# A graph layer's adjacency counts with a base per tile of 128 edges (24 nodes) in place of a base per pair of tiles (48 nodes)

## The chip, the cores and the metric

One core of one Trainium2 chip. The time is that of one execution on the device in microseconds. The kernel before was run three times.

## What is computed

Two layers of a graph network over 1250 nodes with 512 features and 20000 edges, sorted by their destination:

```
h  = relu(layernorm(x))
m  = mish(mish([h[src], h[dst], edge_attr] @ W1 + b1) @ W2 + b2)      # one row per edge
agg = segment_sum(m, dst)
u  = mish([h, agg] @ W3 + b3);  x = x + layernorm(h + u @ W4 + b4)
h  = relu(layernorm(x))
neigh = segment_sum(h[src], dst) / max(degree, 1)
x  = x + layernorm(h @ Ws.T + neigh @ Wn.T + bias)
```

Layer norms have gains and offsets where the reference gives them. The second layer needs, per pair of nodes, how many edges run from one to the other: the adjacency counts. The kernel gets them while it works through the edges for the first layer.

## The kernel before, in words

**Phases.** Up to about 100 us the kernel normalizes the nodes and forms three tables (h @ W1a, h @ W1b and the first half of the W3 product), ten tiles of 128 nodes. Then come the edges, 158 tiles of 128, worked through as 79 pairs of tiles (`PAIRS`), up to about 850 us. Then the node stage (`nodes2_all`) and the neighbour product with the adjacency (`nodes4`), up to 1051 us.

**One pair of edge tiles.** GpSimd gathers the rows of both tables for each tile's ends (L588, and L599 with an addition in the DMA). Row `src` of table a carries 128 float16 numbers more: the one-hot row of `src % 128`. TensorE adds the edge attributes' product and transposes the gathered rows (`z1`, L1574 to L1578). ScalarE and VectorE apply mish to it: ScalarE an exponential (`e1`, L739), VectorE a cap (`cap1`, L1024), ScalarE three more (L743, L747, L751), VectorE the product (`tail1`, L1037) and the split into a high part (`h1_high`, L1048) and a low part (`h1_low`, L1055). TensorE multiplies with W2 in three passes (`z2`: L1595, and L1600, which waits for the low part). VectorE adds the bias (`z2_bias`, L1064); ScalarE (L757 to L769) and VectorE (`cap2`, L1028; `tail2`, L1071) apply mish again. TensorE sums the messages by destination with one-hots of 48 nodes (`sums`, L1616), and VectorE adds the 48 columns x 4 to `aggT` at the pair's base (`add`, L1102).

**The adjacency counts.** The destinations of a pair lie within 48 nodes (`W`) from the pair's base, its smallest destination. For each tile VectorE makes a one-hot of the key `(src // 128) * 48 + dst - base`, 480 columns (`KEYS`) in float16 (`key_hots`, L1088). TensorE multiplies each tile's 128 one-hot rows of `src % 128` with it and accumulates both tiles in bank 7 of PSUM (`adj`, L1629 to L1639). VectorE adds the 10 x 48 numbers to `adjT` at the pair's base (`add_adj`, L1104 to L1110). Both additions read the base into a register first (`base_of`, L1092), by the engine's queue, for an address known only at run time.

**What sets the order.** Each engine's program is written out by hand, with semaphores between them. In the loop VectorE's `step(m, c)` (L1129) goes: cap1(c+1), h1_low(c), cap2(c-1), add(c-3), add_adj(c+1), hots(c-1) (L1081, the 48-column one-hots), key_hots(c+3), ea_split(c+3) (L1017, L1019), tail1(c+1), h1_high(c+1), z2_bias(c), tail2(c-1). TensorE's goes: z2(c), sums(c-2), adj(c+2), z1(c+2). ScalarE's goes: e1(c+1), e2(c-1) (L757), the other three of c+1, the other three of c-1. GpSimd begins a pair's gathers when z1 of the pair two before is done (L627).

**The preparation.** `constants()` (L940) reduces the destinations of each pair to its smallest and largest (L943 to L949), SP sends these to DRAM and reads them back, the smallest to all partitions (L467 to L472). L989 to L1010 form flags (does every pair fit into 48 nodes, are bases in order), the relative destinations and the keys. The largest flag is read into a register by VectorE and TensorE (L1464, L1801); below 48 they take the path described, otherwise one that goes over every window of nodes.

## Time and profile before

| | |
|---|---|
| times of three runs | 1052.78, 1055.56, 1056.67 us (median 1055.56) |
| the profiled execution's own time | 1053.13 us |
| span of its profile | 1051.3 us, mean granted clock 0.994 |
| TensorE busy | 1019.9 us (97%), weight loads 891.0 (85%) |
| VectorE busy | 901.2 us (86%) |
| ScalarE busy | 740.3 us (70%) |
| GpSimd busy | 515.6 us (49%) |

In the profile PE is TensorE's matmuls, PEld its weight loads, DVE VectorE, ACT ScalarE, POOL GpSimd, SP the engine that issues most DMAs; a q behind a name is the engine's queue, which handles waits, register operations and loads by itself. Matmul ends are modelled, and one matmul's record overlaps the next. On VectorE too, a record reaches into the next one's by some 0.08 us, so distances from start to start tell what an operation costs in a row of them.

### The profile page before, as it was taken

How to read it: one execution, taken by the hardware profiler on the slowest of the kernel's cores; microseconds unless marked ns; L12 is line 12 of the kernel's file. 1: busy time of each engine (PE TensorE's matmuls, PEld its weight loads, DVE VectorE, ACT ScalarE, POOL GpSimd, SP SyncE). 2: the span in 40 equal slices, each digit the busy share in tenths (PEclk: the TensorE clock that was granted, in tenths of full speed). 3: DMA queues.
4: the chain of work that ended last, by engine and by line, in shares of the span. 5: the costliest groups of instructions: out<-in, count | busy, mean ns of one | idle time of the engine just before them, and what ended most of it. 6: DMA issues, size and time to landing. Idle time of an engine off the chain costs nothing. (4 is left out here: it accounts for less than half of the span.)

```text
span 1051.3 us, 19157 instructions
## 1 busy us (share of the span) xinstructions
PE 1019.9 (97%) x6042; PEld 891.0 (85%) x6042; DVE 901.2 (86%) x1648; ACT 740.3 (70%) x820; POOL 515.6 (49%) x396
## 2 busy tenths in 40 slices
PE   6899899999999999999999999999999999999997
PEld 5679788888888888888888888888888888887885
DVE  6634999999999999999999999999999987776365
ACT  1412688888888888888888888888888884453221
POOL 0304866666666666666666666666666320111010
PEclk9999999999999999999999999999999999999999
DMA  8674566566666656666566566666566594863364
GB/s 282 175 246 117 131 140 132 131 134 130 135 136 129 134 129 136 131 131 133 127 139 129 127 132 136 133 129 134 129 139 143 142 194 107 152 125 64 55 180 127
DMA packets 87455, 146.00 MB, mean 139 GB/s; under 512 B 25522, under 2 KB 36482, under 8 KB 87426
## 3 DMA queue, kind: packets, MB, share of 16 engines
q0 software_dynamic: 39712, 95.90, 44.8%
q1 hardware_dynamic: 47714, 49.72, 16.9%
q8 instruction: 17, 0.28, 0.1%
q14 instruction: 12, 0.10, 0.0%
HBM read 129.92 MB, written 15.66 MB: 138 GB/s over the span
## 5 line engine op out<-in xcount | busy, mean ns | idle before, releaser
L599 POOL DMA_INDIRECT ga<-tab_b,idx_ab x158 | 263.7, 1669 | 156.9 <-DMA ga<-tab_a,idx_ab 129.8
L588 POOL DMA_INDIRECT ga<-tab_a,idx_ab x158 | 203.0, 1285 | 123.8 <-PE psum L1578 77.5
L1595 PE MATMUL psum<-w_hi,h_hi 128*128 128x512 f32 x632 | 254.5, 403 | 1.4 <-DVE h_hi L1048 1.3
L1595 PE MATMUL psum<-w_lo,h_hi 128*128 128x512 f32 x632 | 247.9, 392 | 0.0
L1616 PEld LDWEIGHTS psum<-onehot,r 128*128 128x128 f32 x1264 | 153.8, 192 | 7.4 <-issue 1.4
L1600 PE MATMUL psum<-w_hi,h_lo 128*128 128x512 f32 x632 | 156.5, 390 | 0.1
L1616 PE MATMUL psum<-onehot,r 128*128 128x48 f32 x1264 | 149.3, 272 | 1.3 <-DVE aggT L1102 1.3
L739 ACT ACTIVATE r<-psum 128x1024 f32<-128x1024 f32 x79 | 81.2, 1028 | 97.0 <-PE psum L1578 97.0
L1595 PEld LDWEIGHTS psum<-w_hi,h_hi 128*128 128x128 f32 x632 | 118.9, 188 | 25.1 <-DVE h_hi L1048 1.7
L1600 PEld LDWEIGHTS psum<-w_hi,h_lo 128*128 128x128 f32 x632 | 118.4, 188 | 25.5 <-DVE h_lo L1055 0.9
L1595 PEld LDWEIGHTS psum<-w_lo,h_hi 128*128 128x128 f32 x632 | 119.1, 188 | 23.3
L1574 PE MATMUL psum<-ea_st,w1c_hi 128*128 128x256 f32 x316 | 121.5, 385 | 2.7 <-DMA ga<-tab_b,idx_ab 1.5
L1578 PE MATMUL psum<-ident,ga 128*128 128x128 f32 x632 | 120.8, 273 | 0.0
L1037 DVE SCALAR_TENSOR_TENSOR h1f<-r,psum 128x512 f32<-128x512 f32 x158 | 101.5, 684 | 3.5 <-ACT r L751 1.2
L1071 DVE SCALAR_TENSOR_TENSOR r<-r,zb 128x512 f32<-128x512 f32 x158 | 101.5, 683 | 1.3 <-ACT r L769 1.1
L1055 DVE TENSOR_TENSOR h_lo<-h1f,h_hi 128x1024 fp32r<-128x1024 f32 x79 | 96.2, 1218 | 0.2 <-DVE aggT L1102 0.2
L1064 DVE TENSOR_TENSOR zb<-psum,b2b 128x1024 f32<-128x1024 f32 x79 | 96.1, 1217 | 0.0
L1575 PE MATMUL psum<-ea_st,w1c_lo 128*128 128x256 f32 x316 | 89.8, 284 | 0.0
L743 ACT ACTIVATE r<-r 128x1024 f32<-128x1024 f32 x79 | 83.3, 1054 | 4.1 <-DVE r L1024 3.7
L747 ACT ACTIVATE r<-r 128x1024 f32<-128x1024 f32 x79 | 83.9, 1062 | 2.5
L769 ACT ACTIVATE r<-r 128x1024 f32<-128x1024 f32 x79 | 83.9, 1062 | 2.5
L751 ACT ACTIVATE r<-r 128x1024 f32<-128x1024 f32 x79 | 83.8, 1061 | 2.5
(141 smaller groups left out, 1996.8 us busy)
## 6 DMA issues: line engine op xcount, KB each, us to landing
ea_raw<-ea_t SPq DMA_DIRECT2D x158, 64.0 KB
adj_d<-adjT SPq DMA_DIRECT2D x10, 320.0 KB, 5.4
adj_in<-adj_d SPq DMA_DIRECT2D x10, 320.0 KB, 3.9
xin<-x SPq DMA_DIRECT2D x10, 256.0 KB, 4.2
tab_h<-hout SPq DMA_DIRECT2D x10, 256.0 KB, 4.9
tab_a<-a_sb SPq DMA_DIRECT2D x10, 256.0 KB, 5.2
tab_b<-b_sb SPq DMA_DIRECT2D x10, 256.0 KB, 4.7
ht<-v_b SPq DMA_DIRECT2D x10, 256.0 KB, 7.8
```

The costliest lines, as they stand in the source:

```text
L588: pool.indirect_dma_start(out=ga[q][:, j, :], out_offset=None, in_=tab_a, in_offset=bass.IndirectOffsetOnAxis(ap=idx_ab[c // 2 % 2][:, q, ...
L599: pool.indirect_dma_start(out=ga[q][:, j, 0:D], out_offset=None, in_=tab_b, in_offset=bass.IndirectOffsetOnAxis(ap=idx_ab[c // 2 % 2][:, q ...
L1037: dve.scalar_tensor_tensor(h1f[:, b, :], r1[:, b, :], 1.0, psum[:, b, :], ALU.subtract, ALU.mult).then_inc(s_h1, 1)
L1055: dve.tensor_tensor(h1_lo[c % 2][:].rearrange("p c e -> p (c e)"), h1f[:].rearrange("p a b -> p (a b)"), h1_hi[c % 2][:].rearrange("p c e ...
L1064: dve.tensor_tensor(zb[q][:], psum[:, 2 + 2 * q:4 + 2 * q, :], b2b[:], ALU.subtract).then_inc(s_zb, 1)
L1071: dve.scalar_tensor_tensor(r2[q][:, j, :], r2[q][:, j, :], 1.0, zb[q][:, j, :], ALU.subtract, ALU.mult).then_inc(s_msg, 1)
L1574: pe.matmul(o, w1c_hi[:, cols], ea_st[q][:], start=True, stop=False)
L1575: pe.matmul(o, w1c_lo[:, cols], ea_st[q][:], start=False, stop=False)
L1578: mm = pe.matmul(oj, ga[q][:, j, cols], ident[:], is_transpose=True, start=False, stop=j == 1)
L1595: pe.matmul(o, h1_hi[q][:, k, j * P:(j + 1) * P], part[slot][:, k, :], start=k + i == 0, stop=False)
L1600: mm = pe.matmul(psum[:, 2 + 2 * q + j, :], h1_lo[q][:, k, j * P:(j + 1) * P], w_hi[slot][:, k, :], start=False, stop=k == C - 1)
L1616: mm = pe.matmul(psum[:, 6, f * W:(f + 1) * W], r2[q][:, j, f * P:(f + 1) * P], onehot[2 * q + j][:, 0:W], start=j == 0, stop=j == 1)
```

## The change

Each tile of a pair gets a base of its own and a range of 24 nodes (`TW`), so its key has 240 columns. The two products of a pair write two halves of bank 7 instead of accumulating in one range, and VectorE adds the two halves in two operations, each at its own tile's base; the 48-column one-hots stand between them. The sums by destination keep their base per pair and 48 columns; that base is now the smaller of the two tiles' ones. The flag counts a tile's width twice.

```
--- before.py
+++ after.py
@@ -53,10 +53,12 @@
 LAST_QUAD = ET - 4 * (QUADS - 1)
 GW = 2 * P
 W = 48
+TW = 24
 BLOCKS = 2 * QUADS
-KEYS = NT * W
+KEYS = NT * TW
...
 LAST_BASE = NP - W
+LAST_TILE_BASE = NP - TW
 APART = 16
 LAST_PAIRS = 4
 FIN = list(range(NT - 2, NT)) + list(range(NT - 4, NT - 2)) + list(range(NT - 4))
...
-    base_d = scratch("base_d", [1, BLOCKS], I32)
-    max_d = scratch("max_d", [1, BLOCKS], I32)
+    base_d = scratch("base_d", [1, 2 * BLOCKS], I32)
+    max_d = scratch("max_d", [1, 2 * BLOCKS], I32)
...
         base_b = sb("base_b", [P, BLOCKS], I32)
         max_row = sb("max_row", [1, BLOCKS], I32)
-        flags = sb("flags", [1, 3 * BLOCKS - APART])
+        tile_base = sb("tile_base", [P, 2 * BLOCKS], I32)
+        tile_max = sb("tile_max", [1, 2 * BLOCKS], I32)
+        flags = sb("flags", [1, 5 * BLOCKS - APART])
...
         dr = sb("dr", [BLOCKS, 2 * P], I32)
-        dr_min = sb("dr_min", [BLOCKS, 1])
-        dr_max = sb("dr_max", [BLOCKS, 1])
-        dr_base = sb("dr_base", [BLOCKS, 1], I32)
-        dr_top = sb("dr_top", [BLOCKS, 1], I32)
+        dr_min = sb("dr_min", [BLOCKS, 2])
+        dr_max = sb("dr_max", [BLOCKS, 2])
+        dr_base = sb("dr_base", [BLOCKS, 2], I32)
+        dr_top = sb("dr_top", [BLOCKS, 2], I32)
...
             sp.wait_ge(s_ix, 5)
-            sp.dma_start(base_d.rearrange("o (a b) -> (o a) b", b=1), dr_base[:]).then_inc(s_based, 16)
-            sp.dma_start(max_d.rearrange("o (a b) -> (o a) b", b=1), dr_top[:]).then_inc(s_based, 16)
+            sp.dma_start(base_d.rearrange("o (a b) -> (o a) b", b=2), dr_base[:]).then_inc(s_based, 16)
+            sp.dma_start(max_d.rearrange("o (a b) -> (o a) b", b=2), dr_top[:]).then_inc(s_based, 16)
             tables_out(0, 0)
             sp.wait_ge(s_based, 32)
-            sp.dma_start(base_b[:], base_d.partition_broadcast(P)).then_inc(s_basein, 16)
-            sp.dma_start(max_row[:], max_d).then_inc(s_basein, 16)
+            sp.dma_start(tile_base[:], base_d.partition_broadcast(P)).then_inc(s_basein, 16)
+            sp.dma_start(tile_max[:], max_d).then_inc(s_basein, 16)
             tables_out(1, 2)
             sp.wait_ge(s_ident, 32)
@@ -940,10 +944,11 @@
             def constants():
                 dve.wait_ge(s_const, N_CONST)
-                dve.tensor_reduce(dr_min[:], dr[:], AX.X, ALU.min).then_inc(s_ix, 1)
-                dve.tensor_reduce(dr_max[:], dr[:], AX.X, ALU.max).then_inc(s_ix, 1)
+                by_tile = dr[:].rearrange("q (b e) -> q b e", b=2)
+                dve.tensor_reduce(dr_min[:], by_tile, AX.X, ALU.min).then_inc(s_ix, 1)
+                dve.tensor_reduce(dr_max[:], by_tile, AX.X, ALU.max).then_inc(s_ix, 1)
                 dve.wait_ge(s_ix, 2)
-                dve.tensor_scalar(dr_min[:], dr_min[:], float(LAST_BASE), None, ALU.min).then_inc(s_ix, 1)
+                dve.tensor_scalar(dr_min[:], dr_min[:], float(LAST_TILE_BASE), None, ALU.min).then_inc(s_ix, 1)
                 dve.wait_ge(s_ix, 3)
                 dve.tensor_copy(dr_base[:], dr_min[:]).then_inc(s_ix, 1)
                 dve.tensor_copy(dr_top[:], dr_max[:]).then_inc(s_ix, 1)
@@ -987,6 +992,13 @@
 
             dve.wait_ge(s_basein, 32)
+            base_of_tile = tile_base[:].rearrange("p (q b) -> p q b", b=2)
+            max_of_tile = tile_max[:].rearrange("p (q b) -> p q b", b=2)
+            dve.tensor_tensor(base_b[:], base_of_tile[:, :, 0], base_of_tile[:, :, 1], ALU.min).then_inc(s_ix, 1)
+            dve.tensor_tensor(max_row[:], max_of_tile[:, :, 0], max_of_tile[:, :, 1], ALU.max).then_inc(s_ix, 1)
+            dve.wait_ge(s_ix, 7)
+            dve.tensor_scalar(base_b[:], base_b[:], float(LAST_BASE), None, ALU.min).then_inc(s_ix, 1)
+            dve.wait_ge(s_ix, 8)
             later, earlier = base_b[0:1, 1:BLOCKS], base_b[0:1, 0:BLOCKS - 1]
             near, top_row = base_b[0:1, APART:BLOCKS], max_row[:, 0:BLOCKS - APART]
             dve.tensor_tensor(flags[:, 0:BLOCKS], max_row[:], base_b[0:1, :], ALU.subtract).then_inc(s_ix, 1)
@@ -994,19 +1006,25 @@
             dve.tensor_tensor(flags[:, 2 * BLOCKS - 1:3 * BLOCKS - 1 - APART], near, top_row, ALU.is_le
                               ).then_inc(s_ix, 1)
             last_group = float((NG - 1) * GW)
-            dve.tensor_scalar(flags[:, 3 * BLOCKS - 1 - APART:], base_b[0:1, PAIRS - LAST_PAIRS:PAIRS - LAST_PAIRS + 1],
+            of_tiles = 3 * BLOCKS - APART
+            dve.tensor_scalar(flags[:, of_tiles - 1:of_tiles], base_b[0:1, PAIRS - LAST_PAIRS:PAIRS - LAST_PAIRS + 1],
                               last_group, None, ALU.is_lt).then_inc(s_ix, 1)
+            dve.tensor_tensor(flags[:, of_tiles:], tile_max[:], tile_base[0:1, :], ALU.subtract).then_inc(s_ix, 1)
             dve.tensor_copy(dst_f[:], dst_i[:]).then_inc(s_ix, 1)
             dve.tensor_scalar(src_a[:], src_i[:], 7, None, ALU.logical_shift_right).then_inc(s_ix, 1)
-            dve.wait_ge(s_ix, 11)
-            dve.tensor_scalar(flags[:, BLOCKS:], flags[:, BLOCKS:], 1000.0, None, ALU.mult).then_inc(s_ix, 1)
+            dve.wait_ge(s_ix, 15)
+            dve.tensor_scalar(flags[:, BLOCKS:of_tiles], flags[:, BLOCKS:of_tiles], 1000.0, None, ALU.mult
+                              ).then_inc(s_ix, 1)
+            dve.tensor_scalar(flags[:, of_tiles:], flags[:, of_tiles:], float(W // TW), None, ALU.mult
+                              ).then_inc(s_ix, 1)
             for j in range(2):
                 of_pair = [a[:].rearrange("p (q b) -> p q b", b=2)[:, :, j] for a in (dst_rel, dst_f)]
                 dve.tensor_tensor(of_pair[0], of_pair[1], base_b[:], ALU.subtract).then_inc(s_ix, 1)
-            dve.wait_ge(s_ix, 14)
+            dve.tensor_tensor(key[:], dst_f[:], tile_base[:], ALU.subtract).then_inc(s_ix, 1)
+            dve.wait_ge(s_ix, 20)
             dve.tensor_reduce(span_max[:], flags[:], AX.X, ALU.max).then_inc(s_flag, 1)
-            dve.scalar_tensor_tensor(key[:], src_a[:], float(W), dst_rel[:], ALU.mult, ALU.add).then_inc(s_ix, 1)
-            dve.wait_ge(s_ix, 15)
+            dve.scalar_tensor_tensor(key[:], src_a[:], float(TW), key[:], ALU.mult, ALU.add).then_inc(s_ix, 1)
+            dve.wait_ge(s_ix, 21)
             dve.wait_ge(s_flag, 1)
             def ea_split(m, c):
@@ -1091,6 +1109,10 @@
                 def base_of(m, c):
                     return dve.value_load(base_b[0:1, bass.ds(2 * m + c, 1)], min_val=0, max_val=LAST_BASE)
+                def base_of_tile_in(m, c, j):
+                    return dve.value_load(tile_base[0:1, bass.ds(4 * m + 2 * c + j, 1)], min_val=0,
+                                          max_val=LAST_TILE_BASE)
+
                 def add(m, c):
                     p = 2 * m + c
@@ -1101,12 +1123,17 @@
                     sums = psum[:, 6, 0:C * W].rearrange("p (c e) -> p c e", c=C)
                     dve.tensor_tensor(dst, dst, sums, ALU.add).then_inc(s_agg, 1)
-                def add_adj(m, c):
-
-                    base = base_of(m, c)
-                    dve.wait_ge(s_adjp, 2 * m + c + 1)
-                    dst = adjT[:, :, bass.ds(base, W)]
-                    dve.tensor_tensor(dst, dst, psum[:, 7, 0:KEYS].rearrange("p (a e) -> p a e", a=NT),
+                def add_adj(m, c, j):
+
+                    p = 2 * m + c
+                    base = base_of_tile_in(m, c, j)
+                    if j == 0:
+                        dve.wait_ge(s_adjp, p + 1)
+                    else:
+
+                        dve.wait_ge(s_adj, 2 * p + 1)
+                    dst = adjT[:, :, bass.ds(base, TW)]
+                    dve.tensor_tensor(dst, dst, psum[:, 7, j * KEYS:(j + 1) * KEYS].rearrange("p (a e) -> p a e", a=NT),
                                       ALU.add).then_inc(s_adj, 1)
                 def every_window(m, c):
@@ -1136,10 +1163,12 @@
                     if begun >= 3 and sorted_tiles:
                         add(m, c - 3)
                     if not last and sorted_tiles:
-                        add_adj(m, c + 1)
+                        add_adj(m, c + 1, 0)
                     if begun >= 1 and sorted_tiles:
                         hots(m, c - 1)
+                    if not last and sorted_tiles:
+                        add_adj(m, c + 1, 1)
                     if ea and sorted_tiles:
                         key_hots(m, c + 3)
                     if ea:
@@ -1169,8 +1198,10 @@
                 cap1(0, 0)
                 if sorted_tiles:
                     dve.wait_ge(s_zadj, 2)
-                    add_adj(0, 0)
+                    add_adj(0, 0, 0)
                 split_w(5)
+                if sorted_tiles:
+                    add_adj(0, 0, 1)
                 low_w(5)
                 tail1(0, 0)
                 h1_high(0, 0, first=True)
@@ -1190,7 +1221,7 @@
                 step(mm, 2, ea=False)
                 step(mm, 3, ea=False)
                 if sorted_tiles:
-                    dve.wait_ge(s_adj, PAIRS)
+                    dve.wait_ge(s_adj, 2 * PAIRS)
                     dve.sem_inc(s_adj_done, 1)
                     add(mm, 1)
                     dve.wait_ge(s_agg, PAIRS - 3)
@@ -1461,7 +1492,7 @@
                         dve.scalar_tensor_tensor(xt[j][:], ht[j][:], rs2[:, j, 1:2], x1t[FIN[i] % 4][:],
                                                  ALU.mult, ALU.add).then_inc(s_res, 1)
-            widest = dve.value_load(span_max[:], min_val=0, max_val=NP)
+            widest = dve.value_load(span_max[:], min_val=0, max_val=2 * NP)
             with dve.If(widest < W):
                 edges(True)
                 nodes2_all()
@@ -1632,10 +1663,10 @@
                         pe.wait_ge(s_pev, 3)
                     else:
-                        pe.wait_ge(s_adj, p)
+                        pe.wait_ge(s_adj, 2 * p)
                     for j in range(2):
-                        mm = pe.matmul(psum[:, 7, 0:KEYS], ga[q][:, j, D:DX].bitcast(F16), keyhot[2 * q + j][:],
-                                       start=j == 0, stop=j == 1)
+                        mm = pe.matmul(psum[:, 7, j * KEYS:(j + 1) * KEYS], ga[q][:, j, D:DX].bitcast(F16),
+                                       keyhot[2 * q + j][:], start=True, stop=True)
                     mm.then_inc(s_adjp, 1)
                 def every_window(m, c, first=False):
@@ -1798,7 +1829,7 @@
                     mm.then_inc(s_nps, 1)
             pe.wait_ge(s_flag, 1)
-            widest = pe.value_load(span_max[:], min_val=0, max_val=NP)
+            widest = pe.value_load(span_max[:], min_val=0, max_val=2 * NP)
             with pe.If(widest < W):
                 edges(True)
                 nodes2_all()
```

## Rows read from the trace of the kernel before

**Rows 1.** Window: length, busy per engine (PE, PEld, DVE, ACT, POOL), clock, DMA.

```profile
400.00:600.00 200.00, 200.00 (x1232) 176.79 (x1230) 192.55 (x362) 171.84 (x171) 125.74 (x95) 1.00 0.62 132
```

**Rows 2.** Instructions of line 1024 from 226 to 812.5 us.

```profile
L1024 DVE TENSOR_SCALAR r<-r x63: 694/695/697, 226.2 to 812.1; 128x1024 f32<-128x1024 f32 x63
```

**Rows 3.** Timeline of TensorE: start us, length us, engine, line, operation, shape, count.

```profile
513.97 1.88 PE L1616 MATMUL psum<-onehot,r 128*128 128x48 f32 x16
515.68 0.57 PE L1637 MATMUL psum<-keyhot,ga 128*128 128x480 f16 x2
515.91 0.46 PE L1574 MATMUL psum<-ea_st,w1c_hi 128*128 128x256 f32 x1
516.21 0.28 PE L1575 MATMUL psum<-ea_st,w1c_lo 128*128 128x256 f32 x1
```

**Rows 4.** Timeline of VectorE over one pair, with the idle time before.

```profile
508.38 1.29 DVE L1071 SCALAR_TENSOR_TENSOR r<-r,zb 128x512 f32<-128x512 f32 x2
509.74 0.69 DVE L1024 TENSOR_SCALAR r<-r 128x1024 f32<-128x1024 f32 x1
510.35 1.22 DVE L1055 TENSOR_TENSOR h_lo<-h1f,h_hi 128x1024 fp32r<-128x1024 f32 x1
...
512.08 0.35 DVE L1102 TENSOR_TENSOR aggT<-aggT,psum 128x192 f32 x1
512.42 0.66 DVE L1109 TENSOR_TENSOR adjT<-adjT,psum 128x480 f32 x1
512.99 0.40 DVE L1081 TENSOR_SCALAR onehot<-iota,dst_rel 128x48 f32<-128x48 f32 x2
513.30 0.59 DVE L1088 TENSOR_SCALAR keyhot<-iota_k,key 128x480 f16<-128x480 f16 x2
513.81 0.28 DVE L1017 CAST ea_st<-ea_raw 128x256 fp32r<-128x256 f32 x1
...
517.73 1.28 DVE L1071 SCALAR_TENSOR_TENSOR r<-r,zb 128x512 f32<-128x512 f32 x2
519.19 0.69 DVE L1024 TENSOR_SCALAR r<-r 128x1024 f32<-128x1024 f32 x1 [0.17 <-ACT r L739]
```

**Rows 5.** Timeline of TensorE's weight loads.

```profile
511.93 1.77 PEld L1600 LDWEIGHTS psum<-w_hi,h_lo 128*128 128x128 f32 x8
```

**Rows 6.** Weight loads of line 1637: count, ns min/median/max, first and last start.

```profile
L1637 PEld LDWEIGHTS psum<-keyhot,ga x158: 95/98/168, 99.7 to 837.9; 128*128 128x128 f16 x158
```

**Rows 7.** VectorE's queue, second register read of a pair, 511.55 to 512.35 us.

```profile
L1092 DVEq FUSED_REGOPS  x2: 46/118/190, 511.6 to 512.0; - x2
L1092 DVEq TENSOR_LOAD <-base_b x1: 310/310/310, 511.7 to 511.7; - x1
```

**Rows 8.** Timeline of ScalarE, the two exponentials.

```profile
508.68 1.03 ACT L739 ACTIVATE r<-psum 128x1024 f32<-128x1024 f32 x1 [1.22 <-PE psum L1578]
509.60 1.05 ACT L757 ACTIVATE r<-zb 128x1024 f32<-128x1024 f32 x1
```

**Rows 9.** VectorE's queue, first register read of the pair.

```profile
L1092 DVEq TENSOR_LOAD <-base_b x1: 306/306/306, 510.8 to 510.8; - x1
```

**Rows 10.** Timeline of VectorE before the first pair.

```profile
98.78 1.23 DVE L898 CAST w_hi<-w_raw 128x2048 fp32r<-128x2048 f32 x1 [9.96 <-DMA ga<-tab_b,idx_ab]
```

**Rows 11.** Timeline of GpSimd in the even stretch.

```profile
509.47 1.08 POOL L588 DMA_INDIRECT ga<-tab_a,idx_ab  x1 [1.45 <-PE psum L1578]
...
512.42 0.19 POOL L580 COPY idx_ab<-ends_i 128x8 int32 x1
513.89 1.66 POOL L599 DMA_INDIRECT ga<-tab_b,idx_ab  x1 [1.28 <-DMA ga<-tab_a,idx_ab]
```

**Rows 12.** VectorE's queue, a register read before the even stretch.

```profile
L1092 DVEq TENSOR_LOAD <-base_b x1: 800/800/800, 189.5 to 189.5; - x1
```

**Rows 13.** Timeline of VectorE, the cap of that pair.

```profile
188.86 0.72 DVE L1024 TENSOR_SCALAR r<-r 128x1024 f32<-128x1024 f32 x1
```

**Rows 14.** Timeline of ScalarE, the first exponential of that pair.

```profile
187.40 1.03 ACT L739 ACTIVATE r<-psum 128x1024 f32<-128x1024 f32 x1 [1.09 <-PE psum L1578]
```

## Prediction

> **What bounds the kernel now.** I read four views in this order. The windows show that between 400 and 600 us TensorE is busy for the whole stretch at full clock, VectorE for 96% of it, ScalarE for 86%, GpSimd for 63% [rows 1]. The line of the first cap (L1024) gives the pace: from its first to its last start in the even stretch there are 62 intervals, (812.1 - 226.2) / 62 = 9.45 us per pair of edge tiles [rows 2]. TensorE's timeline shows no gap in a pair [rows 3], and VectorE's shows how near it is behind [rows 4]: a pair's last operation ends at 517.73 + 1.28 = 519.01 and the next cap starts at 519.19. Back to back, an operation starts about 0.08 us before the record of the one in front ends (509.74 + 0.69 = 510.43, next start 510.35), so VectorE waited 0.26 us for ScalarE in this pair. The pair before ended at 508.38 + 1.29 = 509.67 and the cap came at 509.74, a wait of 0.15. VectorE alone would need 9.19 and 9.30, in the mean 9.25 us. So two engines stand within 0.2 us of each other, and TensorE sets the pace.
>
> The slack back to VectorE is as small elsewhere. TensorE's weights of the third pass (L1600, which needs h1_low, L1055) load at 511.93, and L1055 ends at 510.35 + 1.22 = 511.57: 0.36 us early [rows 4, 5].
>
> **TensorE's part.** The two products of 480 columns end 0.40 us after the sums' last one (513.97 + 1.88 = 515.85; 515.68 + 0.57 = 516.25) [rows 3], so 0.20 each. At 240 columns each is half, 0.10, if the weight loads stay hidden. The upper bound is a row of 256 columns: L1575 ends 0.12 after L1574 (516.37, 516.49). The float16 load is short, 98 ns by the median [rows 6]. The float32 load behind the second product is the risk: 16 sums of only 48 columns come (1.88 - 0.28) / 15 = 0.107 us apart, so such a load needs about 0.11. I take 0.10 + 0.11 = 0.21, bounds 0.20 and 0.24. TensorE alone: 9.45 - 0.19 = 9.26 us per pair.
>
> **VectorE's datapath.** One addition holds the engine from 512.42 to 512.99, 0.57 us. The addition of 192 elements is recorded with 0.35, that of 480 with 0.66: 1.08 ns per element, so 240 fewer save 0.26 and each new one takes 0.31. Two take 0.62, 0.05 more than one. The key one-hots take 0.51 for two (513.30 to 513.81), 0.255 each; the 48-column ones 0.31 for two, 0.155 each. A straight line between these gives 0.20 at 240 columns; bounds are 0.13 (half) and 0.255 (nothing saved). I take 0.20, so 0.11 less per pair. Together VectorE's datapath gets 0.06 us shorter.
>
> The Trainium skill ("VectorE: DVE Perf Modes", Rules for kernel authors) says the contrary of such a split: minimize the count of operations, and it puts some 150 cycles of setup on each. By that (0.16 us, an estimate from the page) the pair would come out about 0.10 longer on VectorE than by the starts in the rows, where 480 elements leave only 0.57 - 0.52 = 0.05 us of fixed cost; half of that would reach the pace found below, 3 us in all.
>
> **VectorE's queue.** Each addition at a run-time address first reads its base into a register, and the queue stands still for it. The one for the addition now begins at 511.6, loads from 511.7 for 310 ns and has a register operation of 190 ns from 512.0 [rows 7]; the addition starts at 512.42, some 0.8 us after the first of them. Today two such reads follow one another, and L1055 and L1028 (the cap of the second layer) cover them. The change adds a third, behind the queue's address arithmetic for the two one-hots (about 0.3 us, my estimate from four such operations that fit under the addition's 0.57). From the first addition's start at 512.42 it begins near 512.72, and the second addition can start at 513.53. The engine would be free at 512.42 + 0.31 + 0.31 = 513.04, so it stalls 0.49 us; with one more arithmetic operation of the queue some 0.08 more, with an early queue nothing. Queued behind are the two key one-hots, the split of the edge attributes, the tail and h1_high, and for these TensorE waits later. VectorE would need 9.25 - 0.06 + 0.49 = 9.68 us per pair: more than now, if nothing gave way.
>
> Something gives way. The first of the reads waits not for VectorE but for ScalarE: it stands behind L1028, which needs the second exponential, ending at 509.60 + 1.05 = 510.65 [rows 8], and the first load starts at 510.8 [rows 9]. The first cap waits for the first exponential (508.68 + 1.03 = 509.71). So once VectorE runs d us behind ScalarE, the three reads stay where they are, and the stall shrinks by d: VectorE's pace is 9.68 - d. How large d may be follows from the loop L1055, third pass, sums, adjacency, first layer, exponential, cap: it closes today with 0.36 us to spare in 9.45. I leave 0.04 for the hand-over, add the 0.19 that TensorE saves, and get d = T - 9.45 + 0.32 + 0.19 = T - 8.94. With T = 9.68 - d this is T = (9.68 + 8.94) / 2 = **9.31 us**, d 0.37. TensorE then waits about 0.05 per pair ahead of its third pass.
>
> **The other edits.** The wait of the second addition for the first (s_adj) is long met at 513.5. TensorE's adjacency product waits for both additions, now of pair c+1 before pair c+2: they would end near 513.9, needed at 515.68, 1.8 us of cover. The preparation has more columns, four more operations of 0.1 to 0.3 us on VectorE and twice the bytes in four small DMAs on SP: VectorE waits 9.96 us for the first gathered rows just behind it [rows 10], so I cost it at nothing; without that cover it would be 1.5 us. GpSimd waits for the first layer in each pair (509.47, idle 1.45) [rows 11] and does not bind. Whether all tiles keep to 24 nodes can be worked out from the reference's inputs: the widest tile of 128 edges spans 18, the flag is 36 of 48 allowed, so the other path isn't taken.
>
> **Sum.** 62 intervals x (9.45 - 9.31) = -8.7 us. The 13 pairs before 226 us run unevenly on late gathers; a load there was held for 800 ns [rows 12] where 306 is usual, so I count nothing for them, bounds -2.5 and +3. The last pairs, without key one-hots to fill, may lose 0.5. In all about -8 against the profiled execution's 1053.13, 1045.1; the median of the runs shown stands 2.4 higher, so 1047.5.
>
> **Rivals.** *The stall stays whole (slower).* The third read collides with GpSimd's descriptors or the queue cannot run ahead, as once before the even stretch: VectorE was 0.43 behind ScalarE there (188.86 against 187.40 + 1.03), about my d, and the load took 800 ns and gave the gain away [rows 12 to 14]. Then T is 9.68 and the time 1055.6 + 62 x 0.23 = 1070; with d only half of what I allow, 1059. It decides from d under 0.23, where T passes 9.45. For it speaks that load; against it, that in the even stretch GpSimd issues nothing between 512.6 and 513.89 [rows 11], where the third read falls. Chance 0.18.
>
> *TensorE's saving in full.* If the queue runs far enough ahead, T is 9.26 and the time 1055.6 - 62 x 0.19 = 1044, with the outer pairs 1041. Against it: the queue is measurably behind already, the present addition starts at 512.42, where the one in front, of 192 elements, would free the engine at 512.08 + 0.05 + 0.21 = 512.34. Chance 0.12. The Trainium skill ("Perfetto Trace Analysis", Identifying the Most-Contended Engine) leads here: improve the engine with the highest occupancy, and TensorE is that one. By that rule alone the sum is 62 x 0.19 = -11.8, and the busy shares agree with it [rows 1].
>
> *No change.* A further queue operation per pair and a d of 0.25 give T of 9.40 to 9.48, so 1052.5 to 1057. Chance 0.18. My own case has 0.52, of which 0.08 falls within 0.5% of the time before.
>
> **How the numbers follow.** A measurement of this kernel tells about 0.5%, 5.3 us, from no change. Faster: 0.44 + 0.12 = 0.56; within: 0.18 + 0.08 = 0.26; slower: 0.18. The range goes from the full TensorE saving, with the early pairs, at 1040 to 1060, half of the slower rival; that leaves out its upper half and little below.
>
> **What would show it.** After the change: L1024 at 9.31 us per pair; L1637 at 240 columns, its two products ending 0.21 after the sums; VectorE no longer waiting for ScalarE at L1024, which starts about 0.4 after L739 ends; a gap of 0.1 to 0.2 us ahead of the second addition; three loads per pair near 306 ns; small gaps on TensorE ahead of L1600's first weight load. I am wrong if the third load is long, if the gap is 0.5 while T stays over 9.45, or if VectorE still waits for ScalarE at L1024.

## The result, and the profile after

The changed kernel takes 1065.83 us (median, 1062.68 to 1067.68) against 1054.23 for the kernel before on the same chip (1052.29 to 1056.67): a ratio of 1.010, interval 1.0071 to 1.0129. It is slower by more than the 0.5% that a measurement can tell. Forecast were 1047.5 and 1040 to 1060. The profiled execution took 1067.68, with a span of 1065.1.

The window of 400 to 600 us of the changed kernel (length; busy PE, PEld, DVE, ACT, POOL; clock; DMA share; GB/s), to be read against [rows 1]:

```profile
400.00:600.00 200.00, 199.97 (x1208) 170.51 (x1208) 193.89 (x374) 171.15 (x168) 118.33 (x95) 1.00 0.64 130
```

The first cap (L1042 now) and VectorE's two lines of register reads from 232.5 to 817.5 us (count, ns min/median/max, first and last start), against [rows 2, 7]:

```profile
L1042 DVE TENSOR_SCALAR r<-r x62: 679/861/870, 232.7 to 817.2; 128x1024 f32<-128x1024 f32 x62
L1110 DVEq TENSOR_LOAD <-base_b x61: 301/309/694, 233.4 to 808.1; - x61
L1113 DVEq TENSOR_LOAD <-tile_base x122: 297/304/324, 234.3 to 810.3; - x122
```

The 62 caps span 61 intervals, so the pace is (817.2 - 232.7) / 61 = 9.58 us per pair where it was 9.45, the forecast being 9.31. There are three reads per pair, and nearly all take 0.3 us. The window's busy shares tell nothing: TensorE still shows 200 of 200. What has changed is the cap's own length, 861 ns instead of 695.

One pair on VectorE's timeline (start, length), beside [rows 4]:

```profile
509.81 0.86 DVE L1042 TENSOR_SCALAR r<-r 128x1024 f32<-128x1024 f32 x1
510.60 1.21 DVE L1073 TENSOR_TENSOR h_lo<-h1f,h_hi 128x1024 fp32r<-128x1024 f32 x1
511.73 0.68 DVE L1046 TENSOR_SCALAR r<-r 128x1024 f32<-128x1024 f32 x1
512.33 0.34 DVE L1124 TENSOR_TENSOR aggT<-aggT,psum 128x192 f32 x1
512.59 0.39 DVE L1136 TENSOR_TENSOR adjT<-adjT,psum 128x240 f32 x1
512.91 0.39 DVE L1099 TENSOR_SCALAR onehot<-iota,dst_rel 128x48 f32<-128x48 f32 x2
513.41 0.40 DVE L1136 TENSOR_TENSOR adjT<-adjT,psum 128x240 f32 x1
513.73 0.47 DVE L1106 TENSOR_SCALAR keyhot<-iota_k,key 128x240 f16<-128x240 f16 x2
514.11 0.48 DVE L1035 CAST ea_st<-ea_raw 128x256 fp32r<-128x256 f32 x1
514.62 0.42 DVE L1037 TENSOR_TENSOR ea_st<-ea_raw,ea_st 64x256 fp32r<-64x256 f32 x1
...
518.23 1.28 DVE L1089 SCALAR_TENSOR_TENSOR r<-r,zb 128x512 f32<-128x512 f32 x2
519.43 0.86 DVE L1042 TENSOR_SCALAR r<-r 128x1024 f32<-128x1024 f32 x1
```

Read from start to start, this pair takes 9.62 us, the one of [rows 4] 9.45. The datapath's terms are as forecast: the two additions 0.32 each (0.57 for the one before), the two key one-hots 0.38 (0.51). The stall is there too: the one-hots hold 0.31 and the second addition starts 0.50 after them, 0.19 lost. What no step of the prediction had is the rest: the cap holds 0.79 instead of 0.61, and the cast of the edge features is recorded with 0.48 instead of 0.28. VectorE waits for no other engine in this pair. The gap of 0.08 that stood ahead of the first addition of the counts in [rows 4] is gone too: 512.59 - 512.33 = 0.26 where it was 512.42 - 512.08 = 0.34.

GpSimd, ScalarE and TensorE in the same pair, beside [rows 11], [rows 8], [rows 3, 5]:

```profile
509.17 0.99 POOL L592 DMA_INDIRECT ga<-tab_a,idx_ab  x1 [1.58 <-PE psum L1609]
510.46 1.05 POOL L592 DMA_INDIRECT ga<-tab_a,idx_ab  x1 [0.30 <-issue]
513.46 1.56 POOL L603 DMA_INDIRECT ga<-tab_b,idx_ab  x1 [1.94 <-DMA ga<-tab_a,idx_ab]
```

```profile
508.32 1.03 ACT L743 ACTIVATE r<-psum 128x1024 f32<-128x1024 f32 x1 [0.68 <-PE psum L1609]
```

```profile
513.81 1.88 PE L1647 MATMUL psum<-onehot,r 128*128 128x48 f32 x16
515.53 0.37 PE L1668 MATMUL psum<-keyhot,ga 128*128 128x240 f16 x2
```

```profile
511.86 1.69 PEld L1631 LDWEIGHTS psum<-w_hi,h_lo 128*128 128x128 f32 x8 [0.34 <-DVE h_lo L1073]
```

The cap starts at 509.81, 0.46 us after the exponential's end (508.32 + 1.03 = 509.35), the lateness d that the prediction put at 0.37 (mean of the 62 caps 0.48). The cap now lies across the gather's issue that began at 509.17, and the cast of 514.11 across the one of 513.46. The two products end 515.90 - 515.69 = 0.21 after the sums, as forecast, and TensorE's weight load waits 0.34 us for h1_low.

Of the profiled span's +13.8 us, 61 x 0.132 = 8.0 are the even stretch (from the 14th cap to the 75th) and 6.8 the 13 pairs before it (from the first cap to the fourteenth 129.8 us, 123.0 before); the ends give 1 back.

### The profile page after: what moved, and what is told of

The parts are those of the page before. It is cut to its first block and busy times, and to the rows that moved or that the text cites. A ratio compares the mean times of both kernels' runs of the same rounds, so it can differ in the third digit from the quotient of the medians.

```text
span 1065.1 us, 19702 instructions
## 1 busy us (share of the span) xinstructions
PE 1023.7 (96%) x6042; PEld 877.0 (82%) x6042; DVE 912.5 (86%) x1733; ACT 747.5 (70%) x820; POOL 503.0 (47%) x396
## 5 line engine op out<-in xcount | busy, mean ns | idle before, releaser
L603 POOL DMA_INDIRECT ga<-tab_b,idx_ab x158 | 267.3, 1692 | 183.8 <-DMA ga<-tab_a,idx_ab 156.1
L592 POOL DMA_INDIRECT ga<-tab_a,idx_ab x158 | 181.5, 1148 | 124.4 <-PE psum L1609 81.0
L1631 PE MATMUL psum<-w_hi,h_lo 128*128 128x512 f32 x632 | 164.1, 401 | 1.6 <-DVE h_lo L1073 1.4
L1631 PEld LDWEIGHTS psum<-w_hi,h_lo 128*128 128x128 f32 x632 | 113.4, 188 | 44.5 <-DVE h_lo L1073 22.6
L1605 PE MATMUL psum<-ea_st,w1c_hi 128*128 128x256 f32 x316 | 116.4, 368 | 12.7 <-DMA ga<-tab_b,idx_ab 7.3
```

The costliest lines, as they stand in the source:

```text
L592: pool.indirect_dma_start(out=ga[q][:, j, :], out_offset=None, in_=tab_a, in_offset=bass.IndirectOffsetOnAxis(ap=idx_ab[c // 2 % 2][:, q, ...
L603: pool.indirect_dma_start(out=ga[q][:, j, 0:D], out_offset=None, in_=tab_b, in_offset=bass.IndirectOffsetOnAxis(ap=idx_ab[c // 2 % 2][:, q ...
L1605: pe.matmul(o, w1c_hi[:, cols], ea_st[q][:], start=True, stop=False)
L1631: mm = pe.matmul(psum[:, 2 + 2 * q + j, :], h1_lo[q][:, k, j * P:(j + 1) * P], w_hi[slot][:, k, :], start=False, stop=k == C - 1)
```

## The experiments

Pace: us per pair over the same 61 intervals. The kernels ran in four jobs, in which the kernel before had medians of 1053.8 to 1055.7. Gap: by how much the step from one start on VectorE to the next is longer than between the same two operations where nothing is missing (mean of the 61 pairs, us), and the operation that stands ahead of it. Cap: its median length. Ratios are to the kernel before in the same job. Three kernels compute something else, as their edits say: "one base", "one addition" and "one wide addition".

| kernel | us | ratio, interval | pace | gap | cap, ns |
|---|---|---|---|---|---|
| before | 1054.2 | | 9.45 | 0.12, sums' addition | 695 |
| changed | 1065.8 | 1.010 (1.0071 to 1.0129) | 9.58 | 0.22, one-hots | 861 |
| reads ahead | 1103.6 | 1.046 (1.0416 to 1.0499) | 10.17 | 1.0, tail 2 | 694 |
| one base | 1048.1 | 0.993 (0.9898 to 0.9961) | 9.30 | 0.19, sums' addition | 710 |
| one addition | span 1044.9 | | 9.25 | 0.21, sums' | 695 |
| gather after cap | 1092.9 | 1.035 (1.0294 to 1.0395) | 9.92 | 0.61, one-hots; 0.21, sums' | 685 |
| before + third read | 1055.2 | 1.000 (0.9976 to 1.0025) | 9.47 | 0.13, one-hots | 691 |
| one wide addition | 1043.9 | 0.989 (0.9861 to 0.9918) | 9.25 | 0.17, sums' | 695 |
| second late | 1074.9 | 1.019 (1.0152 to 1.0235) | 9.75 | 0.48, split | 861 |
| packed | 1042.7 | 0.991 (0.9874 to 0.9943) | 9.29 | 0.19, sums' | 685 |
| second behind keys | 1057.2 | 1.004 (1.0018 to 1.0059) | 9.49 | 0.18, key one-hots | 862 |
| second next | 1064.9 | 1.011 (1.0069 to 1.0146) | 9.54 | 0.22, first addition | 862 |
| packed, hots first | 1072.8 | 1.020 (1.0159 to 1.0247) | 9.76 | 0.28, first addition | 858 |
| before, gather late | 1062.5 | 1.008 (1.0054 to 1.0111) | 9.55 | 0.30, sums' | 684 |

**Reads ahead.** All three reads of a step at its head, ahead of the cap.

```diff
+                    base = bases = None
+                    if sorted_tiles and not last:
+                        if begun >= 3:
+                            base = base_of(m, c - 3)
+                        bases = [base_of_tile_in(m, c + 1, j) for j in range(2)]
                     if not last:
                         cap1(m, c + 1)
...
-                        add(m, c - 3)
+                        add(m, c - 3, base)
...
```

> The changed kernel, whole, with the three register reads of a pair moved to the head of VectorE's step, ahead of the first cap. Theory A (the third read stalls VectorE's queue; moved to where the queue is idle it costs nothing): no gap ahead of the second addition, VectorE back to waiting for ScalarE at the cap, pace 9.26 to 9.32 us per pair, median 1038 to 1046. Rival B (the second addition itself and its place in the order cost the time): pace stays over 9.5, median 1060 or more. Rival C (VectorE's operations are stretched by GpSimd's gathers whatever the reads do): the cap still takes 0.82 us, pace 9.4 to 9.5, median 1050 to 1058.

No theory had this: 10.17 us per pair. The gap went from the one-hots to the cap. In the queue's rows of one pair, and the cap behind them:

```profile
L1110 DVEq TENSOR_LOAD <-base_b x1: 1008/1008/1008, 508.1 to 508.1; - x1
L1113 DVEq TENSOR_LOAD <-tile_base x2: 306/309/312, 509.6 to 510.3; - x2
```

```profile
508.33 1.28 DVE L1089 SCALAR_TENSOR_TENSOR r<-r,zb 128x512 f32<-128x512 f32 x2
511.00 0.69 DVE L1042 TENSOR_SCALAR r<-r 128x1024 f32<-128x1024 f32 x1 [1.39 <-issue]
```

The queue is in order and has little ahead of it: the cap of 511.00 was ready 1.4 us before, and three reads, one of them held for a microsecond, stood ahead of it. "issue" in the bracket is how such a stall shows.

**One base.** The second addition uses the first tile's base; the third read is gone. (It adds the second tile's counts at the wrong columns.)

```diff
-                    base = base_of_tile_in(m, c, j)
+                    if j == 0:
+                        first_base[0] = base_of_tile_in(m, c, 0)
+                    base = first_base[0]
```

> The changed kernel with the second addition at the first tile's base, so two register reads per pair in place of three; the counts of the second tile go to wrong columns. Theory A: the stall ahead of the second addition vanishes, pace 9.27 to 9.35, median 1042 to 1048. Rival B (the addition, not its read): no change, 1063 to 1067.

9.30: without the third read the kernel is faster than before. The read costs 9.58 - 9.30 = 0.28 us per pair, stretched operations included.

**One addition.** The second addition is left out altogether, with its read: half of the counts are missing.

```diff
                         hots(m, c - 1)
-                    if not last and sorted_tiles:
-                        add_adj(m, c + 1, 1)
...
```

> The changed kernel without the second addition (and its read); the second tile's counts are left out. Theory A: hardly faster than with the addition and without its read, pace 9.26 to 9.28, TensorE bound, median 1040 to 1046. Rival B: clearly faster than the kernel with one base for both, by more than 5 us.

Its four timed runs give no usable ratio (1044 to 1083), so only the trace is used: 9.25 us per pair, most of the caps 9.23 to 9.24 apart. VectorE waits 0.23 per pair ahead of the cap here, so this is TensorE's pace: its saving of 0.20 is real. The second addition, which alone holds VectorE for 0.32, shows with only 9.30 - 9.25 = 0.05.

**Gather after cap.** GpSimd starts the gathers once the cap is done, so that they don't meet.

```diff
-                pool.wait_ge(s_pre1, 4 * k + c - 1)
+                pool.wait_ge(s_c1, 4 * k + c - 1)
```

> The changed kernel, whole, with GpSimd's gathers of a pair begun when the cap of the pair two before is done, not its first layer's product; about 1.7 us later in each pair. Rival C (late in the pair, the cap runs into GpSimd's gather and is stretched from 0.69 to 0.86 us): cap back to 0.69, pace 9.45 to 9.52, median 1055 to 1061. If the stretch costs nothing, or moves to another operation: pace 9.58 or more, median 1065 to 1070.

The cap and the cast are short again (685 and 286 ns by the median) though VectorE is as late as before (d 0.48 in the mean), which shows that it was the gathers' issue that stretched them. But the kernel is slower still. One pair:

```profile
L1110 DVEq TENSOR_LOAD <-base_b x1: 972/972/972, 511.3 to 511.3; - x1
```

```profile
513.63 0.41 DVE L1136 TENSOR_TENSOR adjT<-adjT,psum 128x240 f32 x1 [0.26 <-issue]
513.95 0.46 DVE L1099 TENSOR_SCALAR onehot<-iota,dst_rel 128x48 f32<-128x48 f32 x2
514.93 0.41 DVE L1136 TENSOR_TENSOR adjT<-adjT,psum 128x240 f32 x1 [0.52 <-issue]
```

The pair's first read is held for 0.97 us (median of all first reads 0.81), and all that follows in the queue, the third read too, comes later by that.

**Before + third read.** The kernel before with an unused read between the one-hots and the key one-hots.

```diff
                         hots(m, c - 1)
+                    if not last and sorted_tiles:
+                        base_of(m, c + 1)
```

> The kernel before, with one more read of a base that nothing uses, put between the two one-hots and the two key one-hots: the place where the changed kernel has its third read. Theory A (the read makes VectorE's queue run dry for 0.28 to 0.49 us a pair, and the clash with GpSimd's gathers follows from VectorE being late): VectorE alone needs 9.25 + 0.28 to 0.49 = 9.53 to 9.74 us, the loop gives half of the excess back, (9.74 + 9.13) / 2 = 9.44, so the pace stays at 9.45 unless the cap is stretched too: 9.45 to 9.60, 1056 to 1066 us, with a gap of 0.2 to 0.5 behind the one-hots. Theory B (a third read costs nothing by itself, it is the second addition that opens the gap): 9.45, 1055.6 us, and no gap behind the one-hots.

A gap opens, but of 0.13 only (theory A had 0.2 to 0.5): the wide addition ahead of it holds the engine for 0.57 us instead of 0.32. And it costs nothing, since VectorE had time to spare: what it waits ahead of the cap falls from 0.20 to 0.04 per pair, and the pace stays near TensorE's 9.45. The same read costs 0.28 in the changed kernel, where TensorE's 9.25 leaves VectorE no such slack.

**One wide addition.** The changed kernel's products and bases of keys, with one addition of 480 columns at the pair's base (wrong positions).

```diff
-                    base = base_of_tile_in(m, c, j)
+                    base = base_of(m, c)
...
-                    dst = adjT[:, :, bass.ds(base, TW)]
+                    dst = adjT[:, :, bass.ds(base, W)]
...
-                        add_adj(m, c + 1, 1)
...
```

> The changed kernel with its products of 240 columns, and VectorE's load of before: one addition of 480 columns at the pair's base, two reads a pair. It adds the second tile's counts in a wrong shape, so it computes another adjacency matrix. Theory A: this is TensorE's saving by itself: 9.25 us a pair (9.24 to 9.30), first 13 pairs as before or 2 us shorter, 1042 to 1048 us, one-hots' slot 0.31. Theory B (the two narrow products save less than the 0.19 seen in the records, and VectorE's order is what holds the changed kernel): 9.40 or more, 1052 us.

9.25 again, by timed runs 1.1% faster than before: what the narrow products bring when VectorE's queue is left alone.

**Second late.** The second addition behind the key one-hots and the split.

```diff
-                    if not last and sorted_tiles:
-                        add_adj(m, c + 1, 1)
                     if ea and sorted_tiles:
                         key_hots(m, c + 3)
...
                         ea_split(m, c + 3)
+                    if not last and sorted_tiles:
+                        add_adj(m, c + 1, 1)
```

> The changed kernel with its second addition, and so the third read, moved behind the key one-hots and the split of the edge features (about 1.6 us of queued work stands ahead of it instead of 0.7). Same result as the reference. Theory A (the loss is the engine running dry while the queue serves the third read, 0.8 us, with too little work ahead): the gap goes, the cap falls back to 0.70 us, pace 9.28 to 9.40, 1046 to 1053 us: faster than both kernels. Theory B (every third read costs the same 0.28 us wherever it stands, since the queue's total of reads is what is long): gap behind another operation, 9.5 to 9.6, 1062 to 1067 us.

My theory missed. The gap is not gone but has grown from 0.22 to 0.48:

```profile
510.65 0.28 DVE L1035 CAST ea_st<-ea_raw 128x256 fp32r<-128x256 f32 x1
510.96 0.42 DVE L1037 TENSOR_TENSOR ea_st<-ea_raw,ea_st 64x256 fp32r<-64x256 f32 x1
511.90 0.41 DVE L1136 TENSOR_TENSOR adjT<-adjT,psum 128x240 f32 x1 [0.51 <-issue]
```

I had counted the queued work and forgotten the waits in it. The split's subtraction waits for its own cast (which ends at 510.93), and the queue stands at that wait until then; so only the subtraction, 0.45 us, covers the read and its arithmetic, which take the 0.94 from 510.96 to 511.90. Work ahead of a read covers it only if the queue does not stand at a wait for that work first.

**Packed.** Both tile bases in one integer, made once in the preparation, one read for both additions.

```diff
+            dve.scalar_tensor_tensor(max_row[:], base_of_tile[0:1, :, 1], 2048.0, base_of_tile[0:1, :, 0],
+                                     ALU.mult, ALU.add).then_inc(s_ix, 1)
...
-                    return dve.value_load(tile_base[0:1, bass.ds(4 * m + 2 * c + j, 1)], min_val=0,
-                                          max_val=LAST_TILE_BASE)
+                    if j == 0:
+                        both[0] = dve.value_load(max_row[0:1, bass.ds(2 * m + c, 1)], min_val=0,
+                                                 max_val=LAST_TILE_BASE * 2049)
+                        return nc.s_assert_within(both[0] % 2048, 0, LAST_TILE_BASE)
+                    return both[0] // 2048
```

> The changed kernel with both tile bases packed into one integer in the prologue (second base times 2048 plus the first), read once a pair ahead of the first addition and taken apart by register arithmetic. Same result as the reference, two reads a pair as before the change. Theory A (it is the read that costs, 0.28 us a pair): 9.28 to 9.35, one-hots' slot 0.31, 1046 to 1050 us. Theory B (it is the second addition's wait and its dynamic address that cost): slot above 0.45, 9.5 and 1062 us.

1042.7 us: faster than both kernels, 0.9% under the one before and about 2% under the changed one (which ran in another job), with both additions, the wait between them and their run-time addresses kept. So it is the read.

```profile
518.78 0.34 DVE L1131 TENSOR_TENSOR aggT<-aggT,psum 128x192 f32 x1
519.27 0.41 DVE L1143 TENSOR_TENSOR adjT<-adjT,psum 128x240 f32 x1 [0.15 <-issue]
519.60 0.39 DVE L1101 TENSOR_SCALAR onehot<-iota,dst_rel 128x48 f32<-128x48 f32 x2
519.90 0.40 DVE L1143 TENSOR_TENSOR adjT<-adjT,psum 128x240 f32 x1
```

**Second behind keys**, and **second next**: all three reads, the second addition behind the key one-hots, or right behind the first.

```diff
+                    if ea and sorted_tiles:
+                        key_hots(m, c + 3)
                     if not last and sorted_tiles:
                         add_adj(m, c + 1, 1)
-                    if ea and sorted_tiles:
-                        key_hots(m, c + 3)
```

> The changed kernel with all its three reads, the second addition moved behind the two key one-hots, ahead of the split. Same result as the reference. Theory A (what counts is the work that VectorE has in hand between the last wait on its own result and the read: the key one-hots add 0.39 us to it, more than the gap of 0.225): the gap goes, the cap falls to 0.70 us, 9.27 to 9.35 us a pair, 1043 to 1049 us. Theory B (the queue is too long as a whole, so that a gap comes up behind whatever stands ahead of the third read, as it did behind the split): a gap of 0.2 or more behind the key one-hots, 9.55 or more, 1062 us.

```diff
                         add_adj(m, c + 1, 0)
+                        add_adj(m, c + 1, 1)
                     if begun >= 1 and sorted_tiles:
 
                         hots(m, c - 1)
-                    if not last and sorted_tiles:
-                        add_adj(m, c + 1, 1)
```

> The changed kernel with its second addition right behind the first, ahead of the one-hots. Same result as the reference. Theory A: the one-hots (0.31 us) no longer cover the third read, so the gap behind the first addition is 0.225 + 0.31 = 0.53 us; half of the 0.31 shows, 9.58 + 0.16 = 9.74 us a pair, and the cap is at 0.86: 1072 to 1077 us. Theory B (the gap does not hang on the cover): as the changed kernel, 9.58 and 1065 us.

Neither came as theory A had it: 0.39 us more of cover took 0.04 off the gap, 0.31 less put nothing on it. The traces show two reasons. First, what covers a read costs the queue something too. In the pair of the changed kernel shown above, the queue works on the addresses of the two one-hots from 512.22 to 512.49 us, 0.27 for 0.31 of engine work, and on those of the two key one-hots from 513.43 to 513.72, 0.29 for 0.38. So moving them gains or loses 0.04 or 0.09 of cover, not their length. Second, "second next" is no clean test of the read, because its second addition follows the one that it waits for:

```profile
510.54 0.40 DVE L1136 TENSOR_TENSOR adjT<-adjT,psum 128x240 f32 x1
511.07 0.41 DVE L1136 TENSOR_TENSOR adjT<-adjT,psum 128x240 f32 x1
```

It starts 0.13 to 0.16 us after the first one's end in every one of the 61 pairs, and 0.40 + 0.14 - 0.32 is the gap of 0.22, whatever the read does.

**Packed, hots first.** The packed kernel with the one-hots ahead of the first addition.

```diff
+                    if begun >= 1 and sorted_tiles:
+
+                        hots(m, c - 1)
                     if not last and sorted_tiles:
                         add_adj(m, c + 1, 0)
-                    if begun >= 1 and sorted_tiles:
-
-                        hots(m, c - 1)
```

> Both tile bases in one integer as before, and the one-hots moved between the addition of the sums and the first addition of the counts, where a gap of 0.19 us was left. Same result as the reference. Theory A: the gap is covered by the 0.31 us of the one-hots, but TensorE sets the pace: 9.24 to 9.28 us a pair, 1039 to 1043 us, no more than 2 us under the packed kernel without it. Theory B (VectorE still holds the packed kernel): 9.15 to 9.2 and 1035 us.

Both theories missed by 30 us. The edit took the one-hots from between the two additions, and the second waits for the first, with no third read in the kernel:

```profile
524.05 0.39 DVE L1143 TENSOR_TENSOR adjT<-adjT,psum 128x240 f32 x1
524.65 0.40 DVE L1143 TENSOR_TENSOR adjT<-adjT,psum 128x240 f32 x1 [0.20 <-DVE adjT L1143]
```

**Before, gather late.** The same edit as in "gather after cap", in the kernel before.

> The kernel before, with GpSimd's gathers of the next pair begun after VectorE's cap, as in the earlier run of the changed kernel with that edit. Same result as the reference. Theory A (the loss in that run came from its reads, which a later gather leaves held for 0.5 to 1.0 us, and the kernel before has only two of them): the first read is held here too, the slot of the addition of the sums grows by 0.1 to 0.3, VectorE alone goes from 9.26 to 9.4 to 9.6, TensorE covers 0.19 of it: 9.45 to 9.60 us a pair, 1056 to 1066 us, cap at 0.69. Theory B (a later gather delays the data that TensorE waits for, whatever VectorE reads): 9.8 or more, as there (9.92 against 9.58, +0.34), 1075 us or more, and TensorE's first edge product waits for a DMA.

9.55 us, as theory A had it. Its reads are held too (median 352 ns, up to 1073; no more than 323 in the kernel before), so a later gather does that in both kernels, and with two reads it costs 0.10 per pair, with three 0.34. What holds them was not found: in the pair of "gather after cap" shown above, whose read was held from 511.3, GpSimd issued nothing from 510.4 to 512.2.

## Why the prediction was wrong

**The account.** Where VectorE waits for no other engine, the pace is the sum of its own steps from start to start. This is bookkeeping: it says where the time lies, and the experiments above say why. The packed kernel's steps add up to 9.29, 9.10 without its gap. To this comes the gap of each kernel, and the time by which cap, cast and h1_high hold the engine longer: changed 9.10 + 0.22 + 0.27 = 9.59 (measured 9.58); second behind keys 9.10 + 0.18 + 0.22 = 9.50 (9.49); second next + 0.22 + 0.23 = 9.55 (9.54); second late + 0.48 + 0.19 = 9.77 (9.75); packed with hots first + 0.28 + 0.41 = 9.79 (9.76). With the gap alone the changed kernel would stand at 9.32, where the prediction's 9.31 was. That this part agrees so well is luck: the stall ahead of the second addition was 0.10 longer than forecast (0.22 against 0.12), and the gap of 0.12 ahead of the first addition, which the forecast kept from the kernel before, was gone. The 0.27 of the stretched operations was not in it at all.

**The stretched operations.** The means from 240 to 790 us (count; busy us, mean ns; idle before), for the cap, the cast and the first gathers' issue: of the kernel before,

```profile
L1024 DVE TENSOR_SCALAR r<-r 128x1024 f32<-128x1024 f32 x58 | 40.3, 695 | 6.9 <-ACT r L739 4.7
L588 POOL DMA_INDIRECT ga<-tab_a,idx_ab x116 | 150.2, 1295 | 96.1 <-PE psum L1578 73.1 <-issue 23.0
```

of the changed one,

```profile
L1042 DVE TENSOR_SCALAR r<-r 128x1024 f32<-128x1024 f32 x58 | 47.9, 826 | 0.0
L1035 DVE CAST ea_st<-ea_raw 128x256 fp32r<-128x256 f32 x57 | 22.7, 398 | 0.0
L592 POOL DMA_INDIRECT ga<-tab_a,idx_ab x116 | 131.3, 1132 | 94.0 <-PE psum L1609 72.3 <-issue 21.6
```

of the packed one,

```profile
L1044 DVE TENSOR_SCALAR r<-r 128x1024 f32<-128x1024 f32 x59 | 41.1, 696 | 0.0
L592 POOL DMA_INDIRECT ga<-tab_a,idx_ab x120 | 157.9, 1316 | 46.2 <-issue 35.1 <-PE psum L1616 11.0
```

and of the packed one with hots first.

```profile
L1044 DVE TENSOR_SCALAR r<-r 128x1024 f32<-128x1024 f32 x56 | 48.2, 860 | 0.0
L1037 DVE CAST ea_st<-ea_raw 128x256 fp32r<-128x256 f32 x57 | 25.0, 438 | 0.0
L592 POOL DMA_INDIRECT ga<-tab_a,idx_ab x112 | 120.5, 1076 | 119.5 <-PE psum L1616 102.0 <-issue 17.4
```

The cap is long in two of the four, and the issue is shorter there (1.1 against 1.3). But these means of L592 are over both issues of a pair, and mostly one of them meets the cap, so they show no exchange by themselves. Pair by pair it shows. Here is each cap of the even stretch, in the traces of before and of ten kernels in the table (all but reads ahead and the two with a later gather), against the start of the last issue of a first-table gather ahead of it:

| cap starts after the issue's start | caps | cap's length | the issue ends |
|---|---|---|---|
| less than 0.6 us | 310 | 0.68 to 0.73 us, every one | after the cap (0.81 to 0.96 us after its start, where that was 0.2 or more after the issue's) |
| 0.6 to 1.0 us | 281 | 0.855 to 0.872 us, every one | 0.33 to 0.36 us after the cap's start |
| more than 1.0 us | 91 | 0.68 to 0.74 us in 77, 0.78 in 2, 0.87 to 0.89 in 12 | long before |

One of the two is held. An issue that a cap follows within 0.6 us lasts beyond the cap's end, in the changed kernel 1.38 to 1.51 us in its 14 such pairs; where the cap comes later, the issue took 0.99 to 1.03 us in 183 of the 281, and the cap pays 0.17. The limit of 0.6 us holds for these eleven traces only: in "reads ahead" two caps start 0.94 and 0.96 us after the issue's start and take 0.69, with issues of 1.75 and 1.77 us, and twelve that start 1.07 to 1.19 us after it take 0.73 to 0.85.

In the kernel before the cap starts 0.16 to 0.27 us after the issue, in the changed one 0.66 in the mean, and 48 of its 62 caps are over the limit. So 0.4 us of lateness moves it there, and the 0.17 us that this costs make VectorE later still. The Trainium skill ("SBUF — State Buffer", SBUF: two separate sides) has a rule for it: VectorE in a two-port mode and GpSimd share one pair of ports, whichever starts first gets it, and the other is blocked. The traces agree that one of the two is held. They don't agree in the order by the records: a cap that starts 0.5 us after the issue is not held, and the one of 509.81 was held for 0.17 us with 0.35 of the issue still to run. That the issue's record starts before it needs what the cap needs would explain the first; it is a guess, and no run shows what the two share.

The forecast for the profiled execution was 1045.1, and it took 1067.68. Of these 22.6 us, 61 x (9.58 - 9.31) = 16.5 lie in the even stretch and 6.8 in the 13 early pairs; the rest is small and of the other sign. Point by point:

- *TensorE's part* was right: 0.21 for two products instead of 0.40; 9.25 us per pair for TensorE alone ("one addition", "one wide addition") against 9.26.
- *VectorE's datapath, 0.06 shorter*, is the step that failed. Its own terms held (0.32 per addition against 0.31, 0.38 for the key one-hots against 0.40). But it took the length of all other operations from the trace of before, and cap, cast and h1_high came out 0.28 us longer per pair than before. The rows to ask were there: the cap starts 509.74 - 509.47 = 0.27 us after the gather's issue [rows 4, 11]. The prediction made VectorE 0.4 us later and put what it would run into at nothing, without a reason. That 0.6 us is the limit no row of before could tell.
- *VectorE's queue, the third read*: that the read stalls the engine and that lateness shortens the stall was right (three loads near 304 ns, d 0.48 in the mean against 0.37), its size was not. By the prediction's own rule, stall = 0.49 - d, the gap would be 0.49 - 0.48 = 0.01; it was 0.22. The queue needed 0.2 us more than allowed: from the pair's first load to the second addition 2.97 us (median) where the prediction has 513.53 - 510.8 = 2.73. The loop's formula with the stretches is (9.68 + 0.28 + 8.94 + 0.13) / 2 = 9.52 (the cap lies in the loop too), 0.06 under the 9.58 measured.
- *The other edits*: the packed kernel has them all and loses nothing even with one operation more, so they cost nothing that shows. *The 13 early pairs* were counted at nothing, with +3 at most; they lost 6.8. In the kernels without a third read they took 125.9 (packed), 126.6 (one base), 129.2 (one wide addition) and 130.5 us (one addition), so it is not the read alone. Why these 6.8 us came stays open.
- *The rivals*: "the stall stays whole" had the time (1059 to 1070) and the wrong reason. Its load of 800 ns did not come back in the even stretch (longest 694), and d was over its limit of 0.23. "TensorE's saving in full" is nearly what the packed kernel reaches, 1042.7 against 1044 and 1041, though at 9.29 VectorE still sets its pace and not TensorE with 9.25. The Trainium skill ("Perfetto Trace Analysis", Identifying the Most-Contended Engine) ranks the engines by occupancy and has TensorE judged by the busy share of its weight loads, beside its rate of operations, for which no run here has a number. By these shares VectorE is ahead in both windows, 192.6 against 176.8 of 200 us before and 193.9 against 170.5 after. That is right for the changed kernel; in the one before TensorE set the pace.

A VectorE made late by something other than a read is stretched in the same way: in "packed, hots first", late by a wait and with no third read, 61 of 62 caps start 0.6 to 1.0 us after the issue, and the median cap takes 0.858. Not shown are what VectorE and the issue share, what holds the reads at times, and why the 13 early pairs take longer.

## What to carry to other kernels

A read of a run-time address is work of the queue, 0.8 us here: count reads per iteration as operations of their own, and put several small values in one integer before adding one. When you count what covers a read, leave out the work that the queue itself waits for ("second late": 0.45 us of cover left, a gap of 0.48), and take off what the covering operations cost the queue (0.27 us for 0.31 of one-hots). Of two operations where the second waits for the first on the same engine, keep some work between them ("packed, hots first"). Before making an engine later by some tenths of a microsecond, lay its new times over the other engines' timelines: what it runs into may cost as much as the delay.

## What was not expected of the hardware

The length of one and the same cap is about 0.69 or 0.86 us with nothing between, by whether it starts less than 0.6 us or 0.6 to 1.0 us after the start of GpSimd's gather issue (591 caps of eleven traces; "reads ahead" has exceptions). A register read usually takes 0.30 us, and in some arrangements 0.8 to 1.1 (36 and 38 of 61 first reads in "reads ahead" and "gather after cap"); what holds it was not found. Moving two one-hots of 0.155 us each by one place cost 30 us of 1043.
